# Dense count-matrix passes: node rows as the stationary operand, count strips as the moving operand

**Trace summary.** How to read it: one execution, slowest core, us unless ns; L and a number is a source line. 1 busy time by engine, 2 the same in 40 slices (tenths; PEclk the granted TensorE clock), 3 DMA queues, 4 the chain that set the end, 5 groups by cost and what they waited for, 6 DMA issues and landing times.

```text
span 5708.1 us, 74745 instructions
## 1 busy us (share of the span) xinstructions
PE 3561.4 (62%) x25853; PEld 3348.3 (59%) x25854; DVE 3022.3 (53%) x4121; ACT 1591.6 (28%) x2251; POOL 2967.3 (52%) x2764
## 2 busy tenths in 40 slices
PE   0925000009999999645555554166379999699797
PEld 0614000009999999544444444156379889699797
DVE  8736000004454544477777777877854344544445
ACT  0000000005545455200111111033255345455455
POOL 0477777778777787777777777066300000030400
PEclk9955555559999999855555555599789999899998
DMA  9990000018858588033333333055258358588685
GB/s 378 413 393 18 0 0 0 0 31 272 267 164 272 172 270 256 24 95 92 98 99 96 96 96 94 21 151 173 81 191 266 109 175 271 161 281 268 224 267 163
DMA packets 550521, 927.57 MB, mean 162 GB/s; under 512 B 98803, under 2 KB 340041, under 8 KB 537590
## 3 DMA queue, kind: packets, MB, share of 16 engines
q1 hardware_dynamic: 454850, 698.30, 38.7%
q10 hardware_dynamic: 14260, 162.21, 6.9%
q0 software_dynamic: 81152, 63.62, 4.7%
HBM read 692.09 MB, written 231.77 MB: 162 GB/s over the span
## 4 chain that ended last, share of the span: by engine, by line
POOL 43%; PE 25%; issue 15%; DVE 8%; ACTq 3%; DMA 2%; ACT 2%; DVEq 0%; POOLq 0%; SPq 0%
PE banks L792 20%; POOL cells_b L539 16%; POOL cells L522 14%; POOL work L547 13%; ACTq L627 3%; PE banks L865 2%; PE banks L727 2%; DVE big L1377 1%; ACT banks L662 1%; DVE V L1140 1%; DMA cells<-work 1%; DMA work<-gathered 1%; DVE Z L1163 1%; ACT X L582 1%; PE banks L714 0%
## 5 line engine op out<-in xcount | busy, mean ns | idle before, releaser
L792 PE MATMUL banks<-rows,wides 128*128 128x256 f32 x17150 | 2097.5, 285 | 840.4 <-ACT wides L607 768.9
L792 PEld LDWEIGHTS banks<-rows,wides 128*128 128x128 f32 x17150 | 2076.0, 193 | 861.5 <-issue 767.3
L1131 DVE CAST wides<-big 128x768 fp32r<-128x768 f16 (+1 forms) x1380 | 811.5, 592 | 1852.5 <-PE banks L792 1116.0
L607 ACT CAST wides<-big 128x768 fp32r<-128x768 f16 x1380 | 1149.4, 834 | 1666.8 <-PE banks L792 922.4
L539 POOL DMA_INDIRECT cells_b<-queue_i x784 | 904.9, 1154 | 240.9 <-issue 238.5
L547 POOL DMA_INDIRECT work<-tab,stage x832 | 877.9, 1055 | 253.5 <-issue 251.7
L522 POOL DMA_INDIRECT cells<-big x784 | 797.5, 1017 | 298.7 <-issue 238.7
L564 POOL DMA_INDIRECT V<-tab,nodei x100 | 116.6, 1166 | 1223.1 <-DMA tab<-X 916.2
L831 PE MATMUL banks<-ident,work 128*128 128x128 f32 x832 | 193.4, 409 | 457.3 <-DVE work L1240 457.3
L837 PE MATMUL banks<-V,work 128*128 x1664 | 385.4, 425 | 133.3 <-ACT work L656 133.3
L837 PEld LDWEIGHTS banks<-V,work 128*128 128x128 f32 x1664 | 357.9, 327 | 173.1 <-issue 173.1
(11 more groups left out here) (299 smaller groups left out, 3366.8 us busy)
## 6 DMA issues: line engine op xcount, KB each, us to landing
big<-cells SPq DMA_DIRECT2D x490, 416.0 KB
big<-cells SPq DMA_DIRECT2D x490, 384.0 KB
big<-cells_b SPq DMA_DIRECT2D x300, 384.0 KB
cells_b<-work ACTq DMA_DIRECT2D x50, 1600.0 KB
cells<-work ACTq DMA_DIRECT2D x49, 1600.0 KB
gathered<-work SPq DMA_DIRECT2D x104, 512.0 KB, 3.6
work<-gathered SPq DMA_DIRECT2D x104, 512.0 KB, 4.2
big<-cells_b SPq DMA_DIRECT2D x100, 416.0 KB
```

The lines of the kernel that those rows point to most:

```text
L607: act.copy(wides[:, 2 * m % QUEUE, 0:SPLIT * P], halves[:, m % HALVES, 0:SPLIT * P]).then_inc(s_widea, 1)
L792: last = pe.matmul(banks[:, j % 8, i % 2 * 256:i % 2 * 256 + 256], wides[:, q % QUEUE, at * P:(at + 1) * P], rows2[:, s, :], start=(s == 0 ...
L1131: dve.tensor_copy(wides[:, (2 * m + 1) % QUEUE, 0:(tiles - SPLIT) * P], halves[:, m % HALVES, SPLIT * P:tiles * P]).then_inc(s_wided, 1)
```

**Timings so far.**

| what | value |
|---|---|
| time, median of 3 (lowest to highest) | 5707.65 us (5701.78 to 5708.94) |
| the profiled execution: time, span | 5709.94 us, 5708.1 us |
| mean granted clock of TensorE over the span | 0.788 |
| TensorE matmul busy | 3561.4 us (62%) |
| of it the dense matmuls, line 792 | 2097.5 us in 17150 records |
| weight loads of line 792 | 2076.0 us in 17150 records |
| ScalarE widening, line 607 | 1380 of 834 ns |
| VectorE widening, line 1131 | 1380 of 592 ns on average |
| GpSimd scatters into `adj_b`, line 539 | 784, from 1272.1 to 2422.7 us |
| GpSimd gathers of the attention layer, line 547 | 832, from 2424.0 to 3553.7 us |
| pass 0 / pass 3 / pass 4 start | 1274.7 / 4187.4 / 4621.9 us |
| pass 5 / pass 6 start | 4996.1 / 5346.4 us |

**Reference program.**

```python
x = _layernorm(x + _L0_gnn_ref(...))   # three GCN layers: h = segment_sum((h @ W)[src] * norm, dst) + b, relu between
x = _layernorm(x + _L1_gnn_ref(...))   # attention: softmax over the edges of each dst, weighted segment_sum
x = _layernorm(x + _L2_gnn_ref(...))   # SAGE, two layers: segment_sum(x[src], dst) / deg @ Wl + bl + x @ Wr
x = _layernorm(x + _L3_gnn_ref(...))   # two layers: relu(segment_sum(h[dst], src) / degout @ W.T + b)
```

**Patch.** In a dense pass the operands change places: a part of the node rows (128 columns of `rows2`) is stationary, and the widened count tiles stream past it 384 columns at a time (512 for the fuller bank of a 13-tile strip). Both parts add into the same PSUM region, so a strip takes 8 matmuls in place of 12 or 13. A sweep uses four banks, and sweeps take the two sets of four in turn. The sums come out with features on the partitions: ScalarE and VectorE copy two banks each to `V` at the end of a sweep (`flatten`); in passes 0 to 4 TensorE then turns the 12 or 13 tiles back (`turn_over`, after the fifth strip of the next sweep, or at the end of the pass), and they are copied once more (`settle`). In passes 5 and 6 they stay unturned, as the next product needs them, and `turn mean` is gone.

```diff
--- before.py
+++ after.py
@@ -27,6 +27,7 @@
 MOST = 7
 HALVES = 5
 QUEUE = 5
+TURN = 4
 LANDING = 4
 BATCHED = 28
 LATER = 56
@@ -168,7 +169,11 @@
         s_widea = sem("s_widea")
         s_wided = sem("s_wided")
         s_used = sem("s_used")
-        s_out2 = sem("s_out2")
+        s_flata = sem("s_flata")
+        s_flatd = sem("s_flatd")
+        s_over = sem("s_over")
+        s_sumsa = sem("s_sumsa")
+        s_sumsd = sem("s_sumsd")
         s_q = sem("s_q")
         s_src = sem("s_src")
         s_hi = sem("s_hi")
@@ -314,7 +319,7 @@
         ORDER += [f"turn X {n}" for n in range(NB)] + staggered("unmap 3", "turn agg") + HIDDEN
         ORDER += [f"q {n}" for n in range(NB)] + [f"unmap 4 {n}" for n in range(NB)]
         for r in range(2):
-            ORDER += staggered(f"turn mean {r}", f"mean {r}")
+            ORDER += [f"mean {r} {n}" for n in range(NB)]
         BATCH = {name: n for n, name in enumerate(ORDER)}
 
 
@@ -354,17 +359,20 @@
         def first_tile(k, w):
             return sum(sweeps_of(k)[:w])
 
-        def banks_of(k, w):
-            return -(-sweeps_of(k)[w] // 2)
+        def bank_tiles(k, w):
+            tiles = sweeps_of(k)[w]
+            middle = SPLIT + (tiles - SPLIT + 1) // 2
+            return (0, SPLIT // 2), (SPLIT // 2, SPLIT), (SPLIT, middle), (middle, tiles)
+
+        def turned_tiles(k, w, j):
+            a, z = bank_tiles(k, w)[j]
+            return range(first_tile(k, w) + a, first_tile(k, w) + z)
+
+        def sweep_no(k, w):
+            return k * len(SWEEPS) + w
 
         def strip_no(k, w, s):
             return sum(len(sweeps_of(i)) * depth(i) for i in range(k)) + w * depth(k) + s
-
-        def bank_no(k, w, b):
-            return sum(banks_of(k, i) for i in range(w)) + b
-
-        def emptied(k, j):
-            return sum(bank_no(i, len(sweeps_of(i)), 0) for i in range(k)) + j + 1
 
         def registers(engine, row, first, n, most):
             return nc.values_load_multi_w_load_instructions(
@@ -606,6 +614,18 @@
                     act.wait_ge(s_used, 2 * m - QUEUE + 1)
                 act.copy(wides[:, 2 * m % QUEUE, 0:SPLIT * P], halves[:, m % HALVES, 0:SPLIT * P]).then_inc(s_widea, 1)
 
+            def flatten(k, w):
+                act.wait_ge(s_used, 2 * strip_no(k, w, depth(k) - 1) + 1)
+                for j in (0, 1):
+                    a, z = bank_tiles(k, w)[j]
+                    act.copy(Vf[:, (first_tile(k, w) + a) * P:(first_tile(k, w) + z) * P], banks[:, 4 * (w % 2) + j, 0:(z - a) * P]).then_inc(s_flata, 1)
+
+            def settle(k, w):
+                for j in (0, 1):
+                    tiles = turned_tiles(k, w, j)
+                    act.wait_ge(s_over, 4 * sweep_no(k, w) + j + 1)
+                    act.copy(Vf[:, tiles.start * P:tiles.stop * P], banks[:, 4 * (w % 2) + j, 0:len(tiles) * P]).then_inc(s_sumsa, 1)
+
             def dense(k, begun, following):
                 for w in range(len(sweeps_of(k))):
                     for s in range(depth(k)):
@@ -613,8 +633,15 @@
                             high_back(k, s // BT)
                         if not (begun and w == 0 and s == 0):
                             widen(k, w, s)
+                        if w and s == 1:
+                            flatten(k, w - 1)
+                        if w and s == TURN + 2 and k not in BACK:
+                            settle(k, w - 1)
                 if following:
                     widen(k + 1, 0, 0)
+                flatten(k, len(sweeps_of(k)) - 1)
+                if k not in BACK:
+                    settle(k, len(sweeps_of(k)) - 1)
 
             batch_of = lambda buf, n: buf[:, n * BT:(n + 1) * BT, :]
 
@@ -687,8 +714,6 @@
             roots(2)
             for r in range(2):
                 dense(PASSES + r, False, False)
-                for n in range(NB):
-                    evacuate(f"turn mean {r} {n}", batch_of(V, n))
             roots(3)
 
 
@@ -771,29 +796,49 @@
                     last.then_inc(s_smm, 1)
             pe.matmul(src_ps, zeros[:, :], zeros[:, 0:CT], start=False, stop=True, skip_group_check=True).then_inc(s_sources, 1)
 
+            def turn_over(k, w):
+                pe.wait_ge(s_flata, 2 * (sweep_no(k, w) + 1))
+                pe.wait_ge(s_flatd, 2 * (sweep_no(k, w) + 1))
+                for j in range(4):
+                    for i, t in enumerate(turned_tiles(k, w, j)):
+                        last = pe.transpose(banks[:, 4 * (w % 2) + j, i * P:(i + 1) * P], OC[:, t, :], ident[:, :])
+                    last.then_inc(s_over, 1)
+
             def dense(k, first):
-                for w, tiles in enumerate(sweeps_of(k)):
+                back = k in BACK
+                for w in range(len(sweeps_of(k))):
                     for s in range(depth(k)):
                         m = strip_no(k, w, s)
                         if w == 0 and s % BT == 0:
                             pe.wait_ge(s_hp, split_no(k, s // BT) + 1)
-                        for i in range(tiles):
-                            if i == 0:
+                        for side in range(2):
+                            if side == 0:
                                 pe.wait_ge(s_widea, m + 1)
-                            if i == SPLIT:
+                            else:
                                 pe.wait_ge(s_wided, m + 1)
-                            j = bank_no(k, w, i // 2)
-                            if s == 0 and i % 2 == 0:
-                                if j == 4:
-                                    quiet(first)
-                                if j >= 8:
-                                    pe.wait_ge(s_out2, emptied(k, j - 8))
-                            q, at = (2 * m, i) if i < SPLIT else (2 * m + 1, i - SPLIT)
-                            last = pe.matmul(banks[:, j % 8, i % 2 * 256:i % 2 * 256 + 256], wides[:, q % QUEUE, at * P:(at + 1) * P], rows2[:, s, :],
-                                             start=(s == 0 and i % 2 == 0), stop=(s == depth(k) - 1), skip_group_check=True)
-                            if i in (SPLIT - 1, tiles - 1):
-                                last.then_inc(s_used, 1)
-                pe.wait_ge(s_out2, emptied(k, bank_no(k, len(sweeps_of(k)), 0) - 1))
+                            if s == 0 and side == 0 and w == 1:
+                                quiet(first)
+                            if s == 0 and side == 0 and w >= 2:
+                                pe.wait_ge(s_flata if back else s_sumsa, 2 * (sweep_no(k, w - 2) + 1))
+                                pe.wait_ge(s_flatd if back else s_sumsd, 2 * (sweep_no(k, w - 2) + 1))
+                            q = 2 * m + side
+                            for part in range(2):
+                                for j in (2 * side, 2 * side + 1):
+                                    a, z = bank_tiles(k, w)[j]
+                                    last = pe.matmul(banks[:, 4 * (w % 2) + j, 0:(z - a) * P], rows2[:, s, part * D:(part + 1) * D],
+                                                     wides[:, q % QUEUE, (a - side * SPLIT) * P:(z - side * SPLIT) * P],
+                                                     start=(s == 0 and part == 0), stop=(s == depth(k) - 1 and part == 1), skip_group_check=True)
+                            last.then_inc(s_used, 1)
+                        if w and s == TURN and not back:
+                            turn_over(k, w - 1)
+                end = sweep_no(k, len(sweeps_of(k)))
+                if back:
+                    pe.wait_ge(s_flata, 2 * end)
+                    pe.wait_ge(s_flatd, 2 * end)
+                else:
+                    turn_over(k, len(sweeps_of(k)) - 1)
+                    pe.wait_ge(s_sumsa, 2 * end)
+                    pe.wait_ge(s_sumsd, 2 * end)
 
             uses = [0]
 
@@ -897,13 +942,9 @@
                 unmap(f"unmap 4 {n}", n, lambda t, q0, q1: [(q0, OC[:, t, :]), (q1, OC[:, t + 1, :])])
 
             for r in range(2):
-                dense(PASSES + r, f"turn mean {r} 0")
-                for n in range(NB + 1):
-                    if n < NB:
-                        turn(f"turn mean {r} {n}", [V[:, t, :] for t in range(n * BT, (n + 1) * BT)])
-                    if n:
-                        evacuated(f"turn mean {r} {n - 1}")
-                        product(f"mean {r} {n - 1}", n - 1, lambda t: [(V[:, t, :], W[:, 13 + r, :])])
+                dense(PASSES + r, f"mean {r} 0")
+                for n in range(NB):
+                    product(f"mean {r} {n}", n, lambda t: [(V[:, t, :], W[:, 13 + r, :])])
 
 
         @block.vector
@@ -1130,14 +1171,17 @@
                     dve.wait_ge(s_used, 2 * m + 1 - QUEUE + 1)
                 dve.tensor_copy(wides[:, (2 * m + 1) % QUEUE, 0:(tiles - SPLIT) * P], halves[:, m % HALVES, SPLIT * P:tiles * P]).then_inc(s_wided, 1)
 
-            def column_sums(k, w):
-                tiles = sweeps_of(k)[w]
-                for b in range(banks_of(k, w)):
```

(26 more changed lines are left out.)

**Effect.** The kernel now needs 1.6% less time.

The new kernel takes 5620.36 us (median of 8 runs, 5609.43 to 5624.87), the kernel before 5708.3 us beside it (8 runs, 5701.78 to 5726.34). The ratio is 0.9838, with a 95% interval of 0.9825 to 0.985: 88 us less. The profiled execution is a quick one, with a span of 5612.1 us against 5708.1, so the two traces differ by 96 us.

The account below looks back on a forecast made before the run. The prediction took TensorE to bound passes 3 to 6, with DMA next. Its terms, 112 + 15 + 16 + 8 - 13 - 5 = 133 us saved, gave 5575 us, range 5525 to 5640.

Parts of the forecast that it names:

- TensorE bounds the passes and DMA could feed them quicker: Passes 3 to 6: TensorE busy 297 of 299 us, DMA at 0.82 to 0.86 of its engines and next in line.
- a case in which DMA holds the passes up and the gain is about 80 us: Dense passes: DMA gives only 285 GB/s where about 305 are needed, so passes shrink by 15 us less each.
- With some 4 ns left per matmul: Passes 3 to 6: with wider matmuls only this excess over column time remains, 267 us a pass against 295.
- a weight load of about 120 ns: TensorE's dense matmuls: the load limits 256 columns (106.7 ns, one every 120.5 ns); 384 columns (160 ns) would cover it.
- 28 us a pass, 112 us in all: Passes 3 to 6: the forecast saving in TensorE's matmul time from streaming wider matmuls.
- two 128-column fp32r matmuls at about 125 ns: Profile row of the kernel before, two between 2300.17 and 2300.42, read as showing the weight load as the limit.
- Turns of sweeps give 15 us: Passes 3 to 6: some 1.3 us went to the banks at each turn of a sweep; forecast gain 15 us.
- transposes cost 13 us: Passes 3 and 4: 100 added transposes at 131 ns each, a forecast loss of 13 us.
- flatten, turn and copy 5 us at the ends of passes 3 and 4: Ends of passes 3 and 4: the added copying and turning back there would lose some 5 us.
- No transposes of the means before the last products, and a shorter end for VectorE: Passes 5 and 6: missing mean transposes and VectorE's shorter end give about 16 us, an estimate.
- Passes beside the scatters, 8 us forecast: Passes 0 to 2: chain runs through GpSimd's scatters, which may run quicker once strips stop streaming; 8 us gain.

**Why the prediction was right in direction and range, and where its sum was off.**

The prediction was 5575 us (5525 to 5640), 133 us less than before; measured were 5620 us, 88 us less. The main cause of the gain is the number of matmuls. TensorE bounds the seven dense passes, it has 11040 matmuls to do in place of 17150 for the same columns, and at full clock each costs 13.3 ns beyond its columns. With the matmuls of the last four passes cut back to 256 columns, 28 us were lost again, and with those of the first three, 16 us: together half of the 88 us. The rest is at the turns of the sweeps, in the means that stay unturned, and in 8 us of the attention layer that no run explains.

- **TensorE bounds the passes and DMA could feed them quicker: right.** After the change TensorE is busy 285.8 of 285.9 us in pass 5, while DMA moves 291 GB/s at 0.90 of its engines, against 276 at 0.86. The prediction also had a case in which DMA holds the passes up and the gain is about 80 us; the measured 88 us come near it, but not for that reason.
- **"With some 4 ns left per matmul", because a weight load of about 120 ns was taken for the limit that 384 columns would cover: wrong, and the step that failed.** The matmuls come every 120.0 ns at 256 columns and every 173.3 ns at 384: 106.7 and 160 ns of columns at 2.4 GHz, and 13.3 ns at both widths. The excess doesn't go away with wider matmuls; there are only fewer of them. A pass has 850 to 882 fewer, which would be 11 to 12 us. A strip with 13 tiles gives 27 ns of it back (its matmuls of 384 and 512 columns take more than columns and 13.3 ns), so by the strips' periods the four passes on the chain gain 38 us, where the forecast had 28 us a pass, 112 us in all. The Trainium skill (TensorE: Matmul & The Clock Gate, section on the back-to-back issue gap) states 2.5 ns beyond the columns for an isolated matmul at full clock. The trace has more: 13.3 ns for this stream of one weight load per matmul with fp32r operands, and the measurement decides.
- **The evidence for that step, two 128-column fp32r matmuls at about 125 ns, did not bear it.** With the last pass cut to 128 columns the matmuls came every 213.3 ns at 1.2 GHz. Matmuls of 256 columns came every 213 ns at this clock before the change. So a 128-column matmul there costs as much as one of 256 columns; 256 columns already covered whatever sets this least time, and so it gives no reason why 384 would save more. What 128 columns cost in a long stream at full clock, no run shows.
- **"Turns of sweeps give 15 us", transposes cost 13 us, and flatten, turn and copy 5 us at the ends of passes 3 and 4: about right, and on balance 10 us too low.** The turns had cost 1.6 to 1.8 us each, 20.5 us for the twelve in the last four passes. In passes 5 and 6 (the last layer) they now cost nothing. In passes 3 and 4 (the SAGE layers) the transposes take 1.3 to 1.4 us a turn, 8.3 us in all, about 0.1 us a transpose and not 131 ns (the prediction divided 1.05 us by eight, where its row has 1.09). Without any turning these two passes and what follows them took 15.7 us less. These two passes became 10.2 and 10.1 us shorter, 9.1 us of it in the strips: what the two sets of banks give there is mostly spent on the transposes.
- **No transposes of the means before the last products, and a shorter end for VectorE: about 16 us forecast, right.** The stretches behind the last two passes lost 10.7 and 5.3 us. With turning and transposes put back they grew by 10.1 and 5.1 us, and the kernel took 5637.7 us, 17 us more than the new one.
- **Passes beside the scatters, 8 us forecast: right that the chain runs through GpSimd, wrong in how it is coupled.** The scatters went one per strip in each kernel: 1.439 us apart beside strips of 1.440 us, 1.387 us apart beside strips of 1.387 us. They are held up by VectorE's widening copy of each strip: with these copies given to ScalarE the scatters came every 1.277 us and ended 92 us earlier. So shorter strips shorten the chain although the passes themselves are off it: 20 us in the trace. The Trainium skill (SBUF — State Buffer, section on who interferes with whom) gives the rule that a VectorE cast can take the port pair that it shares with GpSimd as a lock for the whole instruction, and that GpSimd then waits. The trace agrees with this rule as far as it goes: a scatter takes 0.97 us where no such copy runs and 1.08 to 1.14 us beside one copy of 0.56 us per 12-tile strip. That it is this lock, no run shows.

As a sum, by the traces: 38 us from fewer matmuls in passes 3 to 6, 12 us from the turns of their sweeps net of the transposes, 20 us from the scatters, 17 us from the stretches between and behind the four passes, 8 us in the attention layer, and 1 us at the starts of passes and in rounding. The step that failed was 74 us too high. The scatters came out 12 us better than forecast, the turns less the transposes 10 us better. Had the other terms come out as forecast, 59 us would have been left and the time would have been 5649 us, outside the range; that it lay inside is luck in part.

**What to carry to other kernels.**

Fit the spacing of matmuls at two widths, at the same granted clock, before you say what covers what: two points separate the column time from a fixed cost, and one row of another shape doesn't. With a fixed cost per matmul, count matmuls; wider ones pay by their number alone (13.3 ns for each one saved here). And when GpSimd is on the chain, look at the distance between its instructions beside VectorE's: if it equals the period of another engine's loop, that loop paces GpSimd, and its speed, or a move of the copies to ScalarE, counts on the chain, as far as the next thing that GpSimd waits for: of 92 us that the scatters gained by such a move, 20 were left.

**What the runs showed that was not expected.**

- Scatters of GpSimd went one to one with VectorE's copies (1.387 us, 1.440 us and 1.560 us apart, as the strips), and every 1.277 us where VectorE had no such copies.
- The 13.3 ns beyond the columns stand at a granted clock of 0.99 to 1.00 alone. At 0.50, at the starts of passes, 256, 384 and 512 columns took 213, 320 and 427 ns, their columns and nothing more.
- With ScalarE widening both halves in passes 0 to 2 the kernel took 5599.5 us in its one run, some 20 us less than the new kernel. ScalarE then sets the pace of these passes (busy 302.9 of 303 us in the first), but the scatters, freed of the copies, end 92 us earlier, and the attention layer's gathers start 20 us earlier.
- 128-column fp32r matmuls in a long stream ran at a granted clock of 0.50, busy without a gap, 213.3 ns each, as long as 256 columns take at that clock; the same columns in 384-column matmuls ran at 0.99 to 1.00. The cause of the low clock is open.
- In the 13-tile strips, whose fuller bank takes 512 columns, these matmuls are followed by the next after 229 and 237 ns, where 512 columns and 13.3 ns make 226.7, and three others are followed after 176, 176 and 182 ns in place of 173.3; the strip takes 1520 ns in place of 1493. What adds the 27 ns was not tried.
